# Wider one-hots for the first unit from two variants of the ids, a ring of five pairs of spread ids, and another order of gram, selection and layer-2 blocks

## The diff under test

Unit 0's one-hots are made two chunks at a time where the count allows: the ids are written to HBM in two variants, the id itself and the id less half the table's number of chunks, both are spread over the partitions, and one instruction compares both with the same row number and writes 128 x 1024. Units 1 to 3 still take one chunk per instruction, from the first variant. The spread ids no longer have a place for all ten pairs but a ring of five, so from the sixth pair on a load waits for the one-hots five pairs earlier, and the last two loads of a unit are issued behind the products' way out and back. On PE the halves of the selected pairs of the next unit, and in units 1 and 2 also the halves of the second layer-2 block, stand between gram chunks; the turns of unit 0's second round move with them.

```diff
+def in_halves(chunks):
+    step = chunks // 2
+    whole = [[], []]
+    for c in range(step // 2):
+        whole[0].append((2 * c, c, 0, 2))
+    if step % 2:
+        whole[0].append((step - 1, step // 2, 0, 1))
+        whole[1].append((0, step // 2, 1, 1))
+    for c in range(step - step // 2, step):
+        whole[1].append((2 * (c - step + step // 2) + step % 2, c, 0, 2))
+    return whole
...
-        ids_wide = sb("ids_wide", [P, N_SEL, UNIT], F16)
+        ids_wide = sb("ids_wide", [P, WIDE_SLOTS, 2, 2, UNIT], F16)
...
+                n = wide_no(u, g)
+                if n >= WIDE_SLOTS:
+                    sp.wait_ge(onehot_ready, 4 * (n - WIDE_SLOTS + 1))
+                variants = 2 if u == 0 else 1
+                sp.dma_start(ids_wide[:, n % WIDE_SLOTS, :, 0:variants, :],
+                             ids_scratch[2 * g:2 * g + 2, u, 0:variants, :].partition_broadcast(P))\
+                  .then_inc(wide_in[n % WIDE_SLOTS], 16)
...
             for u in range(LAST):
-                for w in range(N_PAIRS):
-                    load_wide(u + 1, w)
+                for g in range(WIDE_SLOTS + 3):
+                    load_wide(u + 1, g)
                 sp.wait_ge(gram_emptied, 2 * emptied_no(u + 1, 0, 0))
                 for s in range(Q):
                     rows_out(u, s, slice(0, P), slice(P * s, P * s + P))
                 rows_back(u)
+                for g in range(WIDE_SLOTS + 3, N_PAIRS):
+                    load_wide(u + 1, g)
...
-            nc.vector.tensor_copy(sel_f16[:], sel_ids[:]).then_inc(sel_f16_ready, 1)
+            nc.vector.tensor_copy(sel_f16[:, 0, :], sel_ids[:]).then_inc(sel_f16_ready, 1)
+            dve.wait_ge(half_chunks_ready, len(set(chunks)))
+            nc.vector.tensor_scalar(sel_f16[:, 1, :], sel_ids[:], half_chunks[:, 0:1], None, ALU.subtract)\
+              .then_inc(sel_f16_ready, 1)
...
+                    for place, c, variant, count in halves[k][half] if u == 0 else []:
+                        last = nc.vector.tensor_scalar(
+                            onehot[:, n % RING, place:place + count, :],
+                            ids_wide[:, w % WIDE_SLOTS, at, variant:variant + count, :],
+                            row_ids[chunks[k]][:, c:c + 1], None, ALU.is_equal)
...
-                    select(1, 0)
+                    select(1, 0, (0,))
                     gram(0, 0, 0)
+                    select(1, 0, (1,))
                     gram(0, 0, 1)
                     turn(0, 1, 0)
                     turn(0, 1, 1)
                     gram(0, 0, 2)
+                    for x in range(2, N_TURNS):
+                        turn(0, 1, x)
                     gram(0, 0, 3)
-                    turn(0, 1, 2)
                     select(1, 1, (0,))
                     gram(0, 1, 0)
-                    gram(0, 1, 1)
                     select(1, 1, (1,))
-                    gram(0, 1, 2)
-                    gram(0, 1, 3)
+                    for c in range(1, CHUNKS):
+                        gram(0, 1, c)
...
                     select(u + 1, 0)
-                    turn(u, 1, 2)
-                    select(u + 1, 1)
+                    for x in range(2, N_TURNS):
+                        turn(u, 1, x)
+                    select(u + 1, 1, (0,))
                     gram(u, 1, 0)
+                    select(u + 1, 1, (1,))
                     gram(u, 1, 1)
                     layer2(u - 1, 0)
                     gram(u, 1, 2)
+                    layer2(u - 1, 1, range(0, J1 // 2))
                     gram(u, 1, 3)
-                    layer2(u - 1, 1)
+                    layer2(u - 1, 1, range(J1 // 2, J1))
```

More of the change, by code:

```diff
@@ L28 @@
 RING = 4
-WIDE = 2
+WIDE_SLOTS = 5
 STAGE_SLOTS = 4
@@ L65, in piece_no, with wide_no, places @@
     return 4 * (N_PAIRS * u + g) + 2 * half + at
+def wide_no(u, g):
+    return N_PAIRS * u + g
+def in_halves(chunks):
[9 more added lines that the diff above has]
+    return whole
+def places(chunks, half):
+    return [c + chunks // 2 * v for _, c, variant, count in half for v in range(variant, variant + count)]
 def pair_row(n, m):
@@ L74, in dlrm_tower_kernel @@
     first_chunk = [sum(chunks[:k]) for k in range(N_SEL)]
-    halves = [((0, c // 2), (c // 2, c)) for c in chunks]
-    half_most = max(b - a for h in halves for a, b in h)
+    halves = [in_halves(c) for c in chunks]
+    half_most = max(chunks) // 2
     pair_chunks = [(first_chunk[2 * g], chunks[2 * g] + chunks[2 * g + 1]) for g in range(N_PAIRS)]
@@ L93, in dlrm_tower_kernel @@
         gat_ids = sb("gat_ids", [P, UNITS * ROUNDS * 2 * N_GAT], I32)
-        sel_ids = sb("sel_ids", [P, N_SEL * BATCH // P], I32)
-        sel_f16 = sb("sel_f16", [P, N_SEL * BATCH // P], F16)
-        ids_wide = sb("ids_wide", [P, N_SEL, UNIT], F16)
+        sel_ids = sb("sel_ids", [N_SEL * UNITS, UNIT], I32)
+        sel_f16 = sb("sel_f16", [N_SEL * UNITS, 2, UNIT], F16)
+        half_chunks = sb("half_chunks", [N_SEL * UNITS, 1], F32)
+        ids_wide = sb("ids_wide", [P, WIDE_SLOTS, 2, 2, UNIT], F16)
         tabs = sb("tabs", [P, sum(chunks), PARTS, DIM], BF16)
@@ L120, in dlrm_tower_kernel @@
         tower_ps = psum("tower_ps", [P, 2, UNIT], F32)
-        ids_scratch = nc.dram_tensor("ids_scratch", (UNITS, N_SEL, UNIT), F16, kind="Internal").ap()
+        ids_scratch = nc.dram_tensor("ids_scratch", (N_SEL, UNITS, 2, UNIT), F16, kind="Internal").ap()
         products = [nc.dram_tensor(f"products{u}", ((FIELDS + 1) * G_PITCH, UNIT), F32, kind="Internal").ap()
@@ L129, in dlrm_tower_kernel @@
         scratch_out = sem("scratch_out")
-        wide_in = [sem(f"wide_in{w}") for w in range(N_SEL // WIDE)]
+        half_chunks_ready = sem("half_chunks_ready")
+        wide_in = [sem(f"wide_in{t}") for t in range(WIDE_SLOTS)]
         stage_in = [sem(f"stage_in{t}") for t in range(STAGE_SLOTS)]
@@ L168, in load_stage, with load_wide @@
                   .then_inc(stage_in[g % STAGE_SLOTS], 16)
[L170 to L175, removed]
+            def load_wide(u, g):
+                n = wide_no(u, g)
[5 more added lines that the diff above has]
+                  .then_inc(wide_in[n % WIDE_SLOTS], 16)
             def rows_out(u, s, of, to):
@@ L213, in _ @@
             sp.dma_start(gat_ids[:, 0:first], ids_gat[:, 0:first]).then_inc(gat_ids_in[0], 16)
-            sp.wait_ge(sel_f16_ready, 1)
-            sp.dma_start(ids_scratch.rearrange("u k x -> (u k x)").rearrange("(p x) -> p x", p=P), sel_f16[:])\
+            sp.wait_ge(sel_f16_ready, 2)
+            sp.dma_start(ids_scratch.rearrange("k u v x -> (k u) (v x)"), sel_f16[:].rearrange("p v x -> p (v x)"))\
               .then_inc(scratch_out, 16)
@@ L222, in _ @@
             sp.dma_start(gat_ids[:, first:], ids_gat[:, first:]).then_inc(gat_ids_in[1], 16)
-            for w in range(2, N_SEL // WIDE):
-                load_wide(0, w)
+            for g in range(2, WIDE_SLOTS):
+                load_wide(0, g)
             for g in range(STAGE_SLOTS, N_PAIRS):
                 load_stage(g)
+                if g + 1 in range(WIDE_SLOTS, N_PAIRS):
+                    load_wide(0, g + 1)
             sp.dma_start(w1_sb[:], w1).then_inc(w_in, 16)
@@ L256, in _ @@
         def _(pool):
+            for n, c in enumerate(sorted(set(chunks), reverse=True)):
+                if n > 0:
+                    pool.wait_ge(half_chunks_ready, n)
+                nc.gpsimd.memset(half_chunks[0:UNITS * sum(k <= c for k in chunks), :], float(c // 2))\
+                  .then_inc(half_chunks_ready, 1)
             nc.gpsimd.memset(ident[:], 0.0).then_inc(ident_zero, 1)
@@ L396, in _ @@
                 if u == 0:
-                    gathered(u, 1, 0)
-                    gathered(u, 1, 1)
+                    for x in range(N_TURNS):
+                        gathered(u, 1, x)
                 gram(u, 0, 1, (0, 1))
-                for x in range(2 if u == 0 else 0, N_TURNS):
-                    gathered(u, 1, x)
+                if u > 0:
+                    for x in range(N_TURNS):
+                        gathered(u, 1, x)
                 if u == LAST:
@@ L443, in one_hots @@
             def one_hots(u, g, half):
+                w = wide_no(u, g)
                 if half == 0:
-                    dve.wait_ge(wide_in[g], 16 * (u + 1))
+                    dve.wait_ge(wide_in[w % WIDE_SLOTS], 16 * (w // WIDE_SLOTS + 1))
                 for at in range(2):
@@ L449, in one_hots @@
                         dve.wait_ge(onehot_used, n - RING + 1)
[L450 to L453, removed]
+                    if u > 0:
+                        for place, c in enumerate(places(chunks[k], halves[k][half])):
+                            last = nc.vector.tensor_scalar(
+                                onehot[:, n % RING, place, :], ids_wide[:, w % WIDE_SLOTS, at, 0, :],
+                                row_ids[chunks[k]][:, c:c + 1], None, ALU.is_equal)
+                    for place, c, variant, count in halves[k][half] if u == 0 else []:
```

(18 more changed lines are left out.)

## What the kernel has to compute

```python
e = jnp.stack([tbl_0[ids[:, 0]], ..., tbl_31[ids[:, 31]]], axis=1)   # 2048 x 32 x 64
gram = jnp.einsum('bnd,bmd->bnm', e, e)
z = gram[:, rows, cols]                      # upper triangle, 496 per sample
h = jnp.concatenate([z, dense_ctx], axis=1)  # 512 wide
h = jnp.maximum(h @ W_top1 + b_top1, 0.0)    # 512 -> 512
h = jnp.maximum(h @ W_top2 + b_top2, 0.0)    # 512 -> 256
y = h @ W_top3                               # 256 -> 1
```

## The kernel as it stood

| | before |
|---|---|
| time, median of 3 (lowest to highest) | 469.6 us (468.69 to 470.94) |
| profiled execution: own time, span of its records | 470.84 us, 468.8 us |
| mean granted clock of PE | 0.953 |
| PE, DVE, ACT, POOL busy | 405.4, 230.9, 166.6, 270.9 us |
| chain that ended last, by engine | PE 74%, DVE 13%, issue 8%, DMA 2%, ACT 2% |

### Profiler output for the unedited kernel

One profiled execution on the slowest core, in us unless ns is written; L12 is line 12 of the kernel. 1 busy time (PEld: TensorE's weight loads), 2 busy tenths in 40 slices (PEclk: granted clock), 3 DMA queues, 4 the chain that ended last, 5 costly groups with the idle time before them and its releaser, 6 DMA issues.

```text
span 468.8 us, 15005 instructions
## 1 busy us (share of the span) xinstructions
PE 405.4 (86%) x6516; PEld 229.0 (49%) x6516; DVE 230.9 (49%) x717; ACT 166.6 (36%) x264; POOL 270.9 (58%) x680
## 2 busy tenths in 40 slices
PE   0787789957769999899799999998799999688998
PEld 0443344544435555455455555554445554355476
DVE  2999999712118888006137888016037884000000
ACT  3356746311044443231154434220144444131222
POOL 7888898726408988426418888427318898400000
PEclk9999999996679999999899999999789999799999
DMA  6944821101036822000057822001057311014620
GB/s 183 367 123 142 277 60 45 42 14 20 17 63 132 239 74 61 19 14 16 16 87 152 226 59 51 18 13 21 14 99 140 69 21 21 15 20 75 118 59 0
DMA packets 38235, 37.50 MB, mean 80 GB/s; under 512 B 13781, under 2 KB 26903, under 8 KB 38042
## 3 DMA queue, kind: packets, MB, share of 16 engines
q1 hardware_dynamic: 31594, 29.04, 24.9%
q0 software_dynamic: 6144, 6.30, 7.0%
q10 hardware_dynamic: 432, 1.21, 0.8%
HBM read 28.45 MB, written 8.09 MB: 78 GB/s over the span
## 4 chain that ended last, share of the span: by engine, by line
PE 74%; DVE 13%; issue 8%; DMA 2%; ACT 2%; DVEq 0%; ACTq 0%
PE sel_ps L501 40%; PE tower_ps L546 12%; PE gram_ps L530 11%; DVE onehot L452 9%; PE tower_ps L556 7%; PE gat_ps L515 2%; DVE tabs L440 2%; DVE work L435 2%; PE tower_ps L564 2%; ACT vecs L316 1%; DMA ids_wide<-ids_scratch 1%; DMA ids_scratch<-sel_f 1%; DMA sel_ids<-in_ids_sel_dram 1%; ACT work L333 0%; ACT tabs L309 0%
## 5 line engine op out<-in xcount | busy, mean ns | idle before, releaser
L501 PE MATMUL sel_ps<-onehot,tabs 128*64 128x512 bf16 x2064 | 239.0, 389 | 30.3 <-DVE onehot L452 15.0
L452 DVE TENSOR_SCALAR onehot<-ids_wide,row_ids 128x512 bf16<-128x512 f16 x688 | 202.2, 365 | 124.9 <-PE sel_ps L501 111.6
L275 POOL DMA_INDIRECT rows<-in_tbl_dram,gat_ids x192 | 195.1, 1016 | 115.2 <-DMA rows<-in_tbl_dram,gat_ids 55.2
L501 PEld LDWEIGHTS sel_ps<-onehot,tabs 128*64 128x64 bf16 x2064 | 126.1, 112 | 139.1 <-issue 43.5
L316 ACT COPY vecs<-sel_ps 64x256 f32<-64x256 f32 x160 | 96.9, 606 | 111.0 <-PE sel_ps L501 71.6
L271 POOL MEMSET spare<- 128x1 f32 x480 | 75.5, 157 | 18.4
L530 PE MATMUL gram_ps<-vecs 64*32 64x32 f32 x4096 | 54.9, 206 | 29.8 <-issue 28.6
L530 PEld LDWEIGHTS gram_ps<-vecs 64*32 64x32 f32 x4096 | 45.4, 109 | 53.1 <-issue 49.9
L546 PE MATMUL tower_ps<-work,w_sb 128*128 128x512 f32 (+1 forms) x160 | 61.0, 527 | 0.0
L459 DVE COPY work<-gram_ps 128x512 f32<-128x512 f32 x8 | 5.2, 687 | 72.6 <-PE gram_ps L530 72.6
L546 PEld LDWEIGHTS tower_ps<-work,w_sb 128*128 128x128 f32 x160 | 29.4, 193 | 19.2 <-issue 17.2
(11 more groups left out here) (13 smaller groups left out, 25.3 us busy)
## 6 DMA issues: line engine op xcount, KB each, us to landing
ids_wide<-ids_scratch SPq DMA_DIRECT2D x40, 256.0 KB
rows<-in_tbl_dram,gat_ids POOLq DMA_INDIRECT x192
products<-work SPq DMA_DIRECT2D x12, 248.0 KB
products<-work SPq DMA_DIRECT2D x24, 120.0 KB
work<-in_packed_dram SPq DMA_DIRECT2D x5, 512.0 KB
work<-products SPq DMA_DIRECT2D x9, 256.0 KB
work<-in_packed_dram SPq DMA_DIRECT2D x3, 640.0 KB
work<-in_packed_dram ACTq DMA_DIRECT2D x2, 512.0 KB
```

Of the source, the lines that this page charges most:

```text
L275: nc.gpsimd.indirect_dma_start(out=rows[:, r, k, h, :], out_offset=None, in_=tables[GATHERED[k]], in_offset=bass.IndirectOffsetOnAxis(ap=g ...
L452: last = nc.vector.tensor_scalar(onehot[:, n % RING, c - c0, :], ids_wide[:, k, :], row_ids[chunks[k]][:, c:c + 1], None, ALU.is_equal)
L501: last[at] = nc.tensor.matmul(sel_ps[DIM * at:DIM * at + DIM, n % 2, :], tabs[:, first_chunk[k] + c, part, :], onehot[:, piece_no(u, g, ha ...
```

## Forecast, written ahead of the run

VectorE was taken to set unit 0's pace, with TensorE close behind once the one-hots are wide. The terms summed as 469.6 - 6 - 5 - 3 + 2 = 457.6 us, range 448 to 467.

## On the chip

The kernel now needs 2.2% more time.

| | before | after |
|---|---|---|
| time, median of 10 (lowest to highest) | 470.5 us (467.39 to 475.56) | 480.54 us (476.81 to 482.67) |
| ratio to before, 95% interval | | 1.022 (1.018 to 1.026) |
| profiled execution (not one of the ten): own time, span | 470.84, 468.8 us | 483.24, 481.2 us |
| mean granted clock of PE | 0.953 | 0.933 |
| PE, DVE, ACT, POOL busy | 405.4, 230.9, 166.6, 270.9 us | 413.7, 218.6, 166.6, 277.9 us |

The account below looks back on a forecast made before the run.

Parts of the forecast that it names:

- The wide one-hots: Unit 0 on VectorE: a pair of chunks costs 0.43 us instead of 0.59; 6 us gained, with TensorE then close behind.
- Unit 0's grams: TensorE in unit 0's grams: half pairs between the chunks fill issue gaps and partly keep the clock up; 5 us gained.
- Units 1 and 2: Layer-2 blocks after two grams in a row, 5.17 us against 3.63 undisturbed: three such blocks and fewer gaps give 3 us.
- The ring of five: Id loads: a unit's last two stand behind the products' way out and back; 2 us lost.
- the bad case: Late id loads stall VectorE, then TensorE, some 5 us in each of three units; near 475 us; slower given 0.09.

## Looking back

### Why the prediction was wrong

The prediction said 457.6 us, 12 us faster; the kernel takes 480.5, 2.2% more than before (1.018 to 1.026). The main cause: VectorE's 128x1024 one-hots hold up GpSimd, so the last of unit 0's gathers starts at 96.64 us instead of 88.71, and these gathers and the ones behind them fall on gram chunks. The first chunk takes 8.3 us under them, against 2.4 before and 1.3 with the new order alone. Five runs carry it. With the new order alone the ratio to before is 1.002 (0.999 to 1.005); with the wide one-hots and the new id loads in the old order it is 1.018 (1.009 to 1.026), so the order is not the cause; there the loss lay in unit 1, whose gathers run late too (its layers and grams took 61.0 us instead of 53.75). With everything of the change but one chunk per instruction it is 1.007 (1.003 to 1.010). With the whole change and one memset fewer between unit 0's gathers, which brings GpSimd forward, it is 1.009 (1.006 to 1.012). With the new order, the one-hots and loads of before and one memset more between unit 0's gathers, which puts GpSimd back, it is 1.020 (1.015 to 1.025).

- **The wide one-hots (forecast: VectorE, which sets unit 0's pace, gets faster, 6 us gained).** The price of one was right: 0.43 us forecast, 0.43 measured, against 0.293 for half of it. The gain was not: up to unit 1's first selection 1.5 us came (86.44 us instead of 87.93). With the new id loads but one chunk per instruction that selection started at 89.49 us, so the wide form itself brought 3.0 us, and the loads took back some 1.5 of them. The first spread of ids takes 5.91 us instead of 4.36, and ScalarE waits 12.5 us instead of 5.1 for the tables to come in; with narrow one-hots and the same loads it waits 11.1 us, so this wait goes with the loads. VectorE now stands idle 7.8 us before its one-hots, 4.3 of them for TensorE (0.2 before): a part of what it saves it spends waiting for the next engine.
- **Unit 0's grams (forecast: half pairs between the chunks fill gaps and keep the clock up, 5 us gained).** The order does gain, 3.7 us in its trace: 47.4 us before, 43.6 with the new order alone. In the change the same stretch took 57.0 us, 9.6 more than before. This is the step that failed: I took the issue gaps and the low clock for a matter of what TensorE has between its chunks, and did not ask what GpSimd was doing. That longer instructions on VectorE could delay the gathers, and the gathers the chunks, had no term in the sum. GpSimd stood on the page of before with 58% busy. In the trace before, the gathers without a pause ended at 90 us and the first chunk began at 93.2; that margin of 3 us was the thing to look for.
- **What it costs twice.** While the first chunk was held, TensorE was busy 3.4 of its last 7.7 us, and what came next started slow: the half pair behind it took 5.33 us in the change and 2.78 with the new order alone, 222 ns a matmul against 116. The granted clock over it was 0.50 (1.2 GHz, the lower level) in the change and 1.00 (2.4 GHz) with the new order alone.
- **Units 1 and 2 (forecast: 3 us gained).** The first of the slow layer-2 blocks went from 5.17 to 3.63 us as forecast, and all layer-2 work from 34.0 us of TensorE to 29.7. But half a pair of selection less stands before the first chunk of the second round, where gathers opened by the next unit's pair 0 still run: in unit 1 that chunk took 6.5 us, and the half pair behind it 4.80. In unit 1 layers and grams took 58.0 us instead of 53.75, and 57.0 with the order alone; in unit 2 gain and loss cancel (55.2 us, before 55.0).
- **The ring of five (forecast: id loads that stand behind the products cost 2 us, or some 15 in the bad case).** It cost nothing that the trace shows: in the whole run VectorE waits 3.2 us for ids, all of it at the start. The slower time came by another way than the one I had named.

The Trainium skill, "SBUF — State Buffer", section "SBUF: two separate sides", says that GpSimd shares a pair of ports with VectorE, that a VectorE instruction in a two-port mode holds this pair to its end, and that GpSimd meanwhile cannot write the descriptors of its DMAs. The trace agrees in direction: from 12 to 62 us a gather took 1375 ns instead of 1119 and a small memset 212 instead of 147 beside the wide one-hots, and 1101 and 144 with narrow ones. It does not bear the rule out in full: the narrow one-hots run back to back too and hold GpSimd less, which points to the length of the instruction. No trace names the mode in which these one-hots ran, and no run here tried VectorE instructions that leave the shared pair free.

What stays open: by what way a gather keeps TensorE from issuing small matmuls. The profile calls it "issue". It is not the rows moved, since gathers of 16 rows instead of 128 held a chunk for 6.3 us as full ones did for 6.5. The gathers were not tried apart from the memsets between them. Nor do the traces show where all of the time goes when only the gathers are late: with the new order and one memset more, the one execution that was profiled was the fastest of five, with a first chunk of 3.6 us. The 0.5% between narrow one-hots with the new loads (1.007) and the order alone (1.002) may be the loads or the ring; the intervals overlap, so it may also be nothing.

### What to carry to other kernels

Before you make one engine's instructions longer, look at what shares its way to memory and at when that engine's work ends against the stage behind it: here gathers that ended 8 us later, past a margin of 3 us, cost some 2% of the kernel. A stage of many tiny matmuls can be sensitive to work on other engines that a stage of large ones does not notice: half a pair of selection ran at full speed, 2.78 us, just ahead of the chunk that the same gathers then held for 8.3. So read what every engine does in it, not only the one that is busy. And test an order and a resource change apart: each alone told what the sum hid.

### What the runs showed of the hardware that was not expected

While GpSimd issues indirect gathers every 1.5 us, TensorE soon gets through only four to six matmul records of 64x32 fp32 in 0.75 us; without them 128 go in 1.3 us. In the eight traces all 34 gram chunks that four or more gathers fell on took 5.0 to 9.4 us, and the 202 with one gather or none at most 5.1, half of those with none 1.4 or less; a longer chunk also meets more gathers, so these counts alone prove nothing. Gathers that move an eighth of the rows do the same (6.3 us). A VectorE tensor_scalar of 128x1024 in place of two of 128x512 makes a gather on GpSimd 23% longer (1119 to 1375 ns) and a memset of one element per partition 44% (147 to 212 ns), though VectorE was busy less: 42.2 us instead of 50.0 in the same 50.
